# Loading and measuring the first x of a round in the round in front, with the first q projection one step earlier

### What is the reference?

```python
h = jnp.maximum(_layernorm(x, axis=-1), 0.0)
q = split_heads(h @ Wq.T + bq)
k = split_heads(h @ Wk.T + bk)
v = split_heads(h @ Wv.T + bv)
scores = jnp.einsum('bhqd,bhkd->bhqk', q, k) * scale
scores = jnp.where(mask, -jnp.inf, scores)
attn = jax.nn.softmax(scores, axis=-1)
out = jnp.einsum('bhqk,bhkd->bhqd', attn, v)
...
x = x + out @ Wo.T + bo
h = jnp.maximum(_layernorm(x, axis=-1), 0.0)
mi = jnp.einsum('bkd,od->bko', h, Wi)
mj = jnp.einsum('bkd,od->bko', h, Wj)
x = x + deg[None, :, None] * (mi + b) + jnp.einsum('ij,bjo->bio', a, mj)
```

### Which lines change?

The turn of the first front norm goes from step 6 to step 4, and its q projection from step 7 to step 6; k and v stay at 9 and 11. The statistics, six steps before the turn, and the negated mean, five before, so fall into steps 62 and 63 of the round in front. The first two x loads of a round are issued 14 and 13 steps before the end of the round in front, in place of its own start; the loop also runs for the set-up round and for the one that follows the last.

```diff
-FRONT = ((6, 7, 9, 11), (18, 23, 27, 31), (24, 35, 39, 43), (34, 47, 51, 53))
+FRONT = ((4, 6, 9, 11), (18, 23, 27, 31), (24, 35, 39, 43), (34, 47, 51, 53))
...
+LOAD_X = 14, 13
...
+        self.next = None
+        if earlier:
+            earlier.next = self
...
+    def norms_at(self, s, offset):
+
+        found = [(self, order, job) for order, job in self.plan.norms_at(s, offset)]
+        if self.next:
+            found += [(self.next, order, job) for order, job in self.next.plan.norms_at(s - self.plan.steps, offset)]
+        return found
...
             def a_round(r, b):
-                for i in range(0 if r is SETUP else 2):
-                    load_x(r, i, b)
                 for s in range(r.plan.steps):
                     for u in r.plan.unit_at(s, 2):
                         turn_probs(r, u)
+                    if r.next and r.plan.steps - s in LOAD_X:
+                        load_x(r.next, LOAD_X.index(r.plan.steps - s), b + 1)
...
-                for order, job in r.plan.norms_at(s, -6):
-                    statistics(r, order, job)
-                for order, _ in r.plan.norms_at(s, -5):
-                    negative_mean(r, order)
+                for its, order, job in r.norms_at(s, -6):
+                    statistics(its, order, job)
+                for its, order, _ in r.norms_at(s, -5):
+                    negative_mean(its, order)
...
-                for order, _ in r.plan.norms_at(s, -6):
-                    inverse_deviation(r, order)
+                for its, order, _ in r.norms_at(s, -6):
+                    inverse_deviation(its, order)
```

### Where does the old version spend its time?

How to read it: one execution, slowest core, us unless ns; L and a number is a source line. 1 busy time by engine, 2 the same in 40 slices (tenths; PEclk the granted TensorE clock), 3 DMA queues, 4 the chain that set the end, 5 groups by cost and what they waited for, 6 DMA issues and landing times.

```text
span 1425.7 us, 33643 instructions
## 1 busy us (share of the span) xinstructions
PE 1277.0 (90%) x11840; PEld 871.2 (61%) x11840; DVE 1192.8 (84%) x2836; ACT 1086.9 (76%) x2034; POOL 912.4 (64%) x1333
## 2 busy tenths in 40 slices
PE   2478997999989998999989999899988999889996
PEld 2345664677656775567755776557755677556654
DVE  5469897898979888998879989798888988898873
ACT  3368886787868887788868878688877888788872
POOL 1235676776858667686767768586676866665572
PEclk9879999999999999999999999899999999999998
DMA  6685559645795648854496446955488544963351
GB/s 224 158 173 105 102 109 199 126 101 103 139 193 118 122 96 169 172 106 107 107 201 140 104 102 137 186 116 123 90 174 167 114 110 98 204 107 76 64 93 45
DMA packets 459655, 184.64 MB, mean 130 GB/s; under 512 B 360416, under 2 KB 442848, under 8 KB 459488
## 3 DMA queue, kind: packets, MB, share of 16 engines
q1 hardware_dynamic: 459488, 182.49, 63.3%
HBM read 64.95 MB, written 33.55 MB: 69 GB/s over the span
## 4 chain that ended last, share of the span: by engine, by line
PE 51%; POOL 17%; DVE 12%; DMA 9%; issue 8%; SPq 2%; ACT 2%; DVEq 0%; POOLq 0%; ACTq 0%
PE t_ps L620 13%; PE s_ps L609 10%; PE o_ps L642 8%; PE side_ps L746 7%; POOL probs L1126 6%; PE side_ps L695 5%; DMA h_t<-h 4%; DMA k_op<-qk_next 4%; DVE probs L945 3%; PE o_ps L648 2%; PE side_ps L721 2%; DVE probs L961 2%; DVE probs_t L952 2%; PE side_ps L706 1%; POOL h L378 1%
## 5 line engine op out<-in xcount | busy, mean ns | idle before, releaser
L945 DVE CUSTOM_DVE_ANT_0 probs<-s_ps,mask_add 128x1024 f32<-128x1024 f32 x512 | 625.1, 1221 | 145.6 <-PE s_ps L609 119.2
L801 ACT ACTIVATE probs<-probs,neg_max 128x1024 f32<-128x1024 f32 x512 | 590.2, 1153 | 166.9 <-DVE neg_max L945 164.2
L1126 POOL TENSOR_TENSOR probs<-probs 128x256 f16<-128x256 f32 x512 | 358.6, 701 | 373.9 <-DVE probs L961 373.9
L620 PEld LDWEIGHTS t_ps<-ident,probs 128*128 128x128 f32 x3072 | 366.8, 143 | 168.2 <-issue 57.0
L620 PE MATMUL t_ps<-ident,probs 128*128 128x128 f32 x3072 | 442.2, 278 | 28.2 <-ACT probs_t L807 11.3
L807 ACT COPY probs_t<-t_ps 128x512 f32<-128x512 f32 x512 | 295.8, 578 | 89.1 <-PE t_ps L620 80.7
L609 PE MATMUL s_ps<-k_op,q_op 128*128 128x512 f16 x1024 | 314.5, 390 | 39.5 <-DMA k_op<-qk_next 39.1
L952 DVE COPY probs_t<-t_ps 128x256 f32<-128x256 f32 x512 | 211.2, 413 | 1.8 <-PE t_ps L620 1.4
L642 PE MATMUL o_ps<-probs_t,v_op 128*32 128x256 f32 x3072 | 205.4, 385 | 6.6 <-DVE o L973 5.7
L961 DVE CAST probs<-probs 128x256 f16<-128x256 f32 x512 | 191.6, 374 | 1.2 <-DMA probs_t<-probs 1.1
L609 PEld LDWEIGHTS s_ps<-k_op,q_op 128*128 128x128 f16 x1024 | 86.6, 99 | 134.1 <-issue 54.1
(11 more groups left out here) (78 smaller groups left out, 1316.1 us busy)
## 6 DMA issues: line engine op xcount, KB each, us to landing
x_in<-in_x SPq DMA_DIRECT2D x64, 256.0 KB, 3.1
qk_next<-qk SPq DMA_DIRECT2D x64, 256.0 KB, 2.6
q_op<-qk_next SPq DMA_DIRECT2D x60, 256.0 KB, 4.7
k_op<-qk_next SPq DMA_DIRECT2D x60, 256.0 KB, 5.4
probs_t<-probs SPq DMA_TRANSPOSE x512, 2.5
out<-base SPq DMA_DIRECT2D x32, 256.0 KB, 2.4
v_next<-m SPq DMA_DIRECT2D x24, 256.0 KB, 2.5
v_op<-v_next SPq DMA_DIRECT2D x16, 384.0 KB, 5.0
```

The source lines that it names most:

```text
L620: mm = pe.transpose(t_ps[:, half, P * j:P * j + P], probs[:, buffer(u), P * k:P * k + P], ident32[:, :])
L801: nc.scalar.activation(at, at, ACT.Exp, bias=neg_max[:, u:u + 1], scale=-1.0, accum_out=row_sum[:, u:u + 1]).then_inc(r.sems["exp"], 1)
L945: nc.vector.tensor_tensor_reduce(out=probs[:, buffer(u), :], in0=s_ps[:, u % 2, :], in1=mask_add[:, 2 * qb + qt, :], scale=-1.0, scalar=3e ...
L1126: nc.gpsimd.tensor_tensor(probs16[:, u % 4, 1, :], probs[:, buffer(u), KT * P:N], probs16[:, u % 4, 0, :], ALU.subtract).then_inc(r.sems[" ...
```

### How fast was the old version?

| | |
|---|---|
| time, median of 3 | 1424.91 us (1424.85 to 1429.66) |
| profiled execution, time and span | 1427.46 us, 1425.7 us |
| TensorE matmul busy | 1277.0 us (90%) |
| VectorE busy | 1192.8 us (84%) |
| ScalarE busy | 1086.9 us (76%) |
| GpSimd busy | 912.4 us (64%) |
| chain that ended last | PE 51%, POOL 17%, DVE 12%, DMA 9% |
| of the chain: DMA h_t, DMA k_op | 4%, 4% |

### What was expected?

TensorE was taken to set the pace at a round's start, waiting for turned h before the first q projection; 14 us from that wait plus 2 us from moved work gave 1424.9 - 16 = 1409 us, range 1397 to 1420 us.

### What happened to the run time?

Run time went up by 0.54%.

The kernel with the change takes 1433.38 us (median of 10 runs, 1429.74 to 1438.89) against 1425.32 us for the kernel before beside it: a ratio of 1.0054, with a 95% interval from 1.0038 to 1.0071. It is 8 us slower, where 1409 us was forecast. The profiled execution of after took 1438.89 us, the highest of the ten, so its span (1437.1 against 1425.7 us) shows the loss somewhat large.

The account below looks back on a forecast made before the run.

Parts of the forecast that it names:

- turning h could go out about 4 us earlier: Start of a round: turning h, queued right behind step 3's last key load, goes out at 909.87 us, 4.05 us earlier.
- this would be slack for the projection: First q projection: the earlier turn leaves 2.3 us more slack, against a wait of 1.50 us here, 2.87 us mean.
- the projection falls due 1.75 us earlier: First q projection, one step earlier on TensorE: due behind transposes ending at 915.22 us, 1.75 us earlier.
- the sum: Whole kernel: 2.0 us less wait in each of seven rounds, 14 us, plus 2 us from the start of the round.
- nearly all of the wait lies on the path: TensorE's wait before the first q projection, 2.87 us a round: VectorE and ScalarE stop too, so nearly all counts.
- the work moved in front of the round's first scores is nearly free: End of the round in front: VectorE idles 2.27 us for scores there, so work moved before that gap costs almost nothing.
- what leaves the start of the round: Crowded start of a round: statistics (0.74 us of VectorE) and two loads (1.09 us of queue) leave; 2 us in all.
- The way to slower that I named: Turn caught behind eight q/k loads and an x load, wait stays 2.87 us, last two steps stretch about 1 us: 1432 us.

### Why was the prediction wrong?

The main cause: the first q projection was put one step earlier in TensorE's order, while the turned h it needs (the DMA transpose of the normed rows) lands practically when it did, 22.27 us after a round's first scores in place of 22.97 us, since the transfers queued in front of it set that time. The work of a step, which TensorE had done ahead of the wait, now stands behind it, and the wait grew from 2.87 to 5.03 us a round. With everything else of the change left in and the projection back at step 7 the kernel took 1417.05 us against 1428.75 us before (ratio 0.9918); with the projection alone moved to step 6 it took 1438.91 us (1.0077). The whole change took 1433.38 us against 1425.32 us (1.0054).

**That turning h could go out about 4 us earlier** was right: 13.67 us after a round's first scores in place of 17.22 us in the mean of six rounds, and 4.67 us earlier in the round that was looked at.

**That this would be slack for the projection** is the step that failed. I took the moment of issue for the moment of landing and counted the transfer's time as fixed. The trace of before had shown that it isn't: the turn's time from issue to landing ran from 3.1 to 8.2 us. After the change it was 9.5 us in the round looked at, in place of 4.5, and in the mean of six rounds an issue 3.55 us earlier bought 0.70 us of landing. The transfers land in the order of their issue, the second load of a pair of 256 KB each about 1.2 us behind the first, with the DMA engines at a share of 1.06 to 1.11 over the stretch up to the projection. In this queue the turn came hardly sooner for being queued sooner. The Trainium skill, page "DMA: Bandwidth & Descriptors", section "Queues, rings and completion order", says that each DMA engine consumes descriptors in the order of its ring, though a later one may finish its write before an earlier one; by the first half of that rule the trace agrees, and from the first scores to the turn of h all landings keep the order of issue. That the queue is the cause was tried: with the last pair of q and k loads put behind the turn, h landed at 18.97 us, the projection's wait fell to 1.00 us a round, and the kernel took 1410.03 us (ratio 0.9877), with the projection at step 6 all the same. A second thing held the landing back, and no run separates it: the queue also starts later. The first loads of q and k of the second four heads go out 2.41 us after the first scores in place of 1.16 us, and the DMA engines, never idle there before, stand idle for 1.96 us a round. Counted from these first loads h lands 1.95 us earlier than before (19.86 in place of 21.81 us). By an estimate from these numbers, loads as early as before would have let h land up to 1.25 us sooner, so up to 1.25 us of the 2.16 us by which the wait rose may be theirs; a wait of about 3.8 us would still be left, longer than the 2.87 us before.

**That the projection falls due 1.75 us earlier** was right for the step alone and too small for the whole change. Taken as landing less wait, the projection was due at 22.97 - 2.87 = 20.1 us before; with the projection alone moved to step 6 it was due 1.74 us earlier, and after the whole change at 22.27 - 5.03 = 17.2 us, 2.9 us earlier and more than four times what the landing gained. So the wait did not fall by 2.0 us a round, as the sum had it, but rose by 2.16 us.

**That nearly all of the wait lies on the path** was right, with the sign turned round. The scores of step 12 came 1.8 us a round later (212.0 and 223.1 us in six rounds), and nothing of that was given back in the other steps. The clock has a part in it: after the change all six first projections ran in 2.74 us, at a granted clock of 0.50, which is the lower level of 1.2 GHz. Before, two of the six ran in 1.48 us, at 1.00, and with the projection back at step 7 four did. That is 1.26 us for each projection at the lower level. That the longer wait brought the lower clock is not shown: before, waits of 2.13 and 2.15 us were followed by 1.00, and one of 1.50 us by 0.53.

**That the work moved in front of the round's first scores is nearly free** was right for the round in front and missed the start of the next. From the scores of step 12 to the next round's first scores the six rounds took 791.8 us before and 791.5 us after. But with the statistics' steps in front of it GpSimd's last split of the probabilities starts 0.71 us after the first scores in the round looked at, and no longer 0.59 us ahead of them, and the loads of the second heads wait for it: they are the late first loads told above. The net gain of all but the place of the projection was 0.8%, as the run with the projection back at step 7 shows (1417.05 us), where I had counted 2 us for what leaves the start of the round; the early turn and the loads taken out of it were not tried apart from each other.

**The way to slower that I named**, the turn caught behind the eight loads of q and k with the x load among them, was the mechanism that came, and its 1432 us lies near the result. But its sum was wrong: it let the wait stay as it was and charged the end of the round with 1 us, which took no longer. The wait itself grew, so that the time came near is luck. At a chance of 0.07 it was far underrated; a DMA share of 1.11 over the first 22 us of a round stands in the trace of before.

### What carries over to other kernels?

Before moving a consumer forward because its transfer is issued earlier, read when the transfers ahead of it in the queue land: in a full queue like this one the order of the queue set the landing far more than the time of issue (3.55 us of issue bought 0.70 us of landing). An engine that works in order, as TensorE does here, holds back all that stands behind a wait, so a consumer whose data come at a fixed time belongs behind all the work that can be done until then. To bring one landing forward, put a less urgent transfer behind it (here that took the kernel from 1.0054 to 0.9877 of the time before), and look at what then waits for that one. And look for stretches in which the queue stands empty ahead of such a jam: work that delays the first issue there may delay all that follows in it.

### What did the runs show that was not expected?

One pair of loads moved by one step, 2 of the 15 transfers issued between a round's first scores and the turn of h, brought the landing of h forward by 3.3 us and the time from 1.0054 to 0.9877 of the kernel before. Issuing a transfer also took longer at the start of a round: turning the first h held the queue's issuer for 1.2 to 3.5 us before the change and 1.4 to 3.9 us after it, where the median of all 64 turns is 1.24 us in both. That the jam in the queue is the reason is likely and was not tried. And one step in the place of one projection of 12 matmuls was worth 0.8% in the old order of loads and 1.4% in the new (1.0054 / 0.9918 = 1.0137).
